# Digit rows of the count-matrix one-hots read from a PSUM bank, count groups on three banks instead of four

## The chip, the cores and the metric

The kernel runs on one core of one Trainium2 chip. The metric is the device time of one execution in microseconds (us), the median of three runs.

## What is computed

A residual network of four graph layers over 12500 nodes with 128 features and 200000 edges. Each layer's result is added to its input and normalised by rows:

```python
x = layernorm(x + L0(x, src, dst))              # mean over incoming edges, one product, relu
x = layernorm(x + L1(x, edge_index))            # two complex layers; each: product, relu,
                                                #   w[0]*h + sum_k w[1+k] * h[nbrs[:, k]]  (32 neighbours)
x = layernorm(x + L2(x, src, dst, edge_type))   # attention over edges with 200 relations
x = layernorm(x + L3(x, src, dst))              # two graph convolutions of a single start row

def L1_neighbours(src, dst, N):
    nodes, nbr = concat([src, dst]), concat([dst, src])
    order = lexsort((nbr, nodes))
    return nbr[order].reshape(N, 2 * E // N)    # sorted edge ends, cut into N rows of 32
```

The change lies in the second layer, L1, whose neighbour sum `sum_k h[nbrs[:, k]]` is taken twice with the same 32 neighbours per node, once for a complex `h` (its real and its imaginary part) and once for the next layer's real input.

## The kernel before, in words

Nodes are held in 98 tiles of 128. The program is written by hand, engine by engine: every engine has one instruction stream in a fixed order, and semaphores tie the streams together. No scheduler moves anything.

**Two ways to sum neighbours.** For some node tiles the neighbours' rows are gathered by GpSimd's indirect DMAs and added on VectorE. For the others the sum is a matrix product: for a tile a count matrix is built (how often node *m* is a neighbour of node *n*, 12544 x 128, in bf16), and TensorE multiplies it with all node rows, which lie in SBUF split into three bf16 pieces (`split`, 384 columns). In the first window (L1's first layer) 52 tiles are summed by products (`DENSE`) and 46 by gathers.

**How a count matrix is built.** A tile has 32 groups of neighbour entries (`GROUPS`). An entry is cut into a low digit (its last seven bits) and a high digit. For each group `b`:
- `hot_vector` (VectorE) makes one-hots. Once in four groups a `tensor_tensor` (L1399) compares four groups' low digits with `iota_quad`, a row 0..127 with each number four times (512 bf16). For each group a `tensor_scalar` (L1404) compares a row of 392 bf16 numbers, `high_iota`, with the group's high digit, one number per partition. Both rows stand in SBUF: `iota_quad` as a tensor of its own, `high_iota` in the room of `b1`. Before a tile's first group four small instructions (L1388 to L1394) cut out the digits. The one-hots of groups of four stand in two buffers each, so VectorE is at most eight groups ahead of TensorE.
- `count_tensor` (TensorE, L1412) multiplies low and high one-hots into a PSUM bank, one group to a bank, four banks in turn (`count_bank`): group `b` waits until the group four before it was copied out (`counted`).
- `count_scalar` (ScalarE, L1418) copies the 392 columns as bf16 into the tile's count matrix. There are two such matrices, in turn. A tile's first copy waits until the product with the matrix two tiles earlier is done.

**The order of the work.** In `first_tensor` one step of a counter `now` issues one count group for 34 groups ahead and then 3 or 4 of the 98 products (`dense_tensor`, L1426) of the present tile; so do the first 1664 steps (`ROUND`: 52 tiles of 32 groups), called **stretch A** here. The matrices also go to DRAM. In the next 1664 steps, **stretch B**, they come back in reverse order and are multiplied with the imaginary parts, whose `split` is loaded by two large DMAs at the turn from A to B. On VectorE `first_vector` follows the same counter, five groups further ahead (`HOT_AHEAD` 39): one-hots, sums of finished products (L1539 to L1543), gathered batches where a table puts them (`first_batch`, L1484 `tensor_reduce` over four buffers, then L1487), and the end of each finished tile (L1564 to L1611, spread over 35 steps). In B the VectorE stream also has the relation scores of the third layer woven in (L1725, L1727).

**Gathers.** GpSimd's stream in the first window is nothing but indirect DMAs (`first_round`, L1462): batches of four rows per node, for 23 tiles ("folded") followed by four more DMAs that add into the same four buffers, issued after the first four have landed. Five buffers (`FIRST_SLOTS`) bound how far GpSimd runs ahead of L1484.

**The second window** (L1's second layer, real input) multiplies the 52 stored matrices again and builds 18 more (`BUILT`) at its end: 576 groups, **the tail** here, with the same `hot_vector`, `count_tensor` and `count_scalar`. Its gathers (L1756, reduced at L1769) are 28 tiles.

`codes_gpsimd` and `codes_vector` make `high_iota` and the high digit's offset once, before the first group.

## Time and profile before

| | |
|---|---|
| median of three runs | 9962.77 us (9959.43 to 9967.66) |
| span of the profiled execution | 9952.3 us |
| own time of that execution | not listed beside the span; the median is 10.5 us above the span |
| busy, of the span | PE 78%, PEld 61%, DVE 80%, ACT 60%, POOL 70% |
| mean granted TensorE clock | 0.742 of full |
| stretch A (first to last count group) | 2695.7 to 3845.7 us |
| stretch B, to the end of the first window | to about 4961 us |
| tail of the second window | about 5930 to 6340 us |

PE is TensorE's products, PEld its weight loads (beside the products), DVE is VectorE, ACT ScalarE, POOL GpSimd, SP SyncE. Busy time is the union of an engine's instructions: two that overlap by some tens of ns count once, so a group's busy time can be below its count times its mean. Shares of busy time over the whole span say little here, since every stage has another limit; the rows below are of the stages that the change touches.

### The profile page before, as it was taken

The page shows a single profiled execution, that of the slowest core. Times are in us where ns is not written, and L with a number is a line of the kernel's source. Part 1 is how long each engine was busy: PE and PEld are TensorE (multiplying, and loading weights), DVE is VectorE, ACT ScalarE, POOL GpSimd, SP SyncE. Part 2 cuts the span into 40 slices and gives each one's busy share as a digit, 9 for nine tenths or more (in the row PEclk, how much of TensorE's full clock was granted, in tenths as well). Part 3 has the DMA queues.
Part 4 walks back from the last instruction along what each step waited for, and adds up shares of the span by engine and source line. Part 5 has one row for each costly group of instructions (what it writes and reads, how often), then busy time and mean ns, then how long its engine had stood idle before and what let it go on. Part 6 is the DMA issues. An engine that isn't in the chain of part 4 may idle for free.

```text
span 9952.3 us, 178573 instructions
## 1 busy us (share of the span) xinstructions
PE 7715.9 (78%) x39865; PEld 6093.7 (61%) x39865; DVE 7995.6 (80%) x24833; ACT 5948.5 (60%) x18344; POOL 6964.8 (70%) x7476
## 2 busy tenths in 40 slices
PE   4444444554799998998898999888888888848887
PEld 3333444444477777777677777666666666636665
DVE  7776666666888887999867778788888888899999
ACT  6777777777977773111100016688888888846665
POOL 0377777777188887777678876566666666649994
PEclk6555555556899999999899999855565555557776
DMA  2322222222688888877766652322222222210000
GB/s 52 52 53 54 52 53 53 53 52 59 219 242 242 239 236 270 288 286 284 249 239 224 229 203 61 80 50 49 50 50 49 50 49 50 49 27 1 1 1 27
DMA packets 530134, 1151.52 MB, mean 116 GB/s; under 512 B 147135, under 2 KB 398211, under 8 KB 508751
## 3 DMA queue, kind: packets, MB, share of 16 engines
q0 software_dynamic: 241872, 477.23, 20.3%
q10 hardware_dynamic: 22752, 517.02, 13.2%
q1 hardware_dynamic: 264478, 145.85, 5.6%
q8 instruction: 363, 5.95, 0.2%
q14 instruction: 669, 5.47, 0.2%
HBM read 886.72 MB, written 259.31 MB: 115 GB/s over the span
## 4 chain that ended last, share of the span: by engine, by line
DVE 24%; PE 23%; POOL 22%; issue 13%; ACT 12%; DVEq 2%; DMA 2%; SPq 1%; ACTq 0%; POOLq 0%
POOL onehot L2198 10%; PE bank L1426 8%; POOL step_data L1756 7%; ACT bank_tile L1188 3%; POOL step_data L1462 3%; PE bank_tile L2055 3%; DVE keys L1484 2%; DVE keys L1112 2%; PE bank L1052 2%; ACT onehot L1041 2%; DVE keys L1121 2%; POOL gather_ring L1462 2%; ACT onehot L1039 2%; PE bank_tile L2065 2%; DVE keys L2035 2%
## 5 line engine op out<-in xcount | busy, mean ns | idle before, releaser
L1027 POOL DMA_INDIRECT gather_ring<-mean_rows,step_data x1660 | 1596.7, 962 | 745.9 <-issue 324.8
L1052 PE MATMUL bank<-gather_ring,onehot 128*128 128x130 f32 x3320 | 946.2, 449 | 1131.9 <-DVE arena L1085 960.8
L1426 PE MATMUL bank<-arena 128*128 128x384 bf16 x8526 | 1639.1, 332 | 29.6 <-DMA arena<-split_out 26.4
L1426 PE MATMUL bank<-arena,keys 128*128 128x384 bf16 x8526 | 1627.1, 331 | 10.9 <-DMA arena<-split_im 10.9
L1052 PEld LDWEIGHTS bank<-gather_ring,onehot 128*128 128x128 f32 x3320 | 793.7, 301 | 1278.4 <-issue 1048.7
L1426 PEld LDWEIGHTS bank<-arena 128*128 128x128 bf16 x8526 | 1180.7, 139 | 297.8 <-issue 58.8
L1426 PEld LDWEIGHTS bank<-arena,keys 128*128 128x128 bf16 x8526 | 1178.9, 139 | 272.2 <-issue 36.9
L1756 POOL DMA_INDIRECT step_data<-next_rows,window_idx x896 | 1045.2, 1167 | 349.4 <-issue 264.0
L1462 POOL DMA_INDIRECT step_data<-hidden,window_idx x888 | 1064.6, 1199 | 297.7 <-issue 264.0
L1979 POOL DMA_INDIRECT gather_ring<-attention_rows,step_data x834 | 786.6, 943 | 436.1 <-PE bank_tile L2055 224.4
L1979 POOL DMA_INDIRECT keys<-attention_rows,step_data x826 | 779.5, 944 | 384.8 <-PE bank_tile L2055 223.4
L2198 POOL TENSOR_SCALAR onehot<-iota_row,step_data 128x128 f32<-128x128 f32 x1660 | 960.2, 603 | 0.0
L1039 ACT ACTIVATE onehot<-iota_row,step_data 128x128 f32<-128x128 f32 x1660 | 644.2, 388 | 436.0 <-PE bank L1052 410.4
L2226 ACT ACTIVATE gather_ring<-gather_ring,window_idx 128x128 f32<-128x128 f32 x1660 | 666.0, 401 | 295.7 <-DVE gather_ring L2209 269.5
L1462 POOL DMA_INDIRECT gather_ring<-hidden,window_idx x584 | 693.7, 1188 | 177.9 <-issue 175.8
L1085 DVE TENSOR_TENSOR arena<-arena,bank 128x130 f32 x1660 | 482.1, 290 | 404.2 <-DVE arena L1085 230.8
L2209 DVE SCALAR_TENSOR_TENSOR gather_ring<-first_row,keys,l3b 128x128 f32<-128x128 f32 x1660 | 710.8, 428 | 0.2
L1041 ACT ACTIVATE onehot<-onehot,ones 128x128 f32<-128x128 f32 x1660 | 666.6, 402 | 53.8
L2097 ACT ACTIVATE step_small<-arena,step_small 128x1 f32 x1660 | 491.3, 296 | 313.2 <-DVE step_small L2025 286.6
L2065 PE MATMUL bank_tile<-ident,keys 128*128 128x128 f32 x1328 | 580.0, 437 | 123.4 <-DVE keys L2035 116.8
L1217 ACT ACTIVATE small<-small,eps 128x1 f32<-128x1 f32 x392 | 120.6, 308 | 894.7 <-DVE small L1213 883.2
L2017 DVE SCALAR_TENSOR_TENSOR arena<-arena,step_small,bank_tile 128x129 f32 x1328 | 465.5, 351 | 206.8 <-ACT step_small L2097 99.8
(350 smaller groups left out, 20262.2 us busy)
## 6 DMA issues: line engine op xcount, KB each, us to landing
keys<-count_rows ACTq DMA_DIRECT2D x50, 3136.0 KB
arena<-count_rows ACTq DMA_DIRECT2D x50, 3136.0 KB
count_rows<-arena ACTq DMA_DIRECT2D x26, 3136.0 KB
count_rows<-keys ACTq DMA_DIRECT2D x26, 3136.0 KB
gather_ring<-mean_rows,step_data POOLq DMA_INDIRECT x1660
step_data<-next_rows,window_idx POOLq DMA_INDIRECT x896
step_data<-hidden,window_idx POOLq DMA_INDIRECT x888
gather_ring<-attention_rows,step_data POOLq DMA_INDIRECT x834
```

What stands on the lines that cost most here:

```text
L1027: e.indirect_dma_start(ring_at(rings.slot(name, i), SUM_COLS, SUMS - 1), None, rows, bass.IndirectOffsetOnAxis(src_idx[:, i:i + 1], 0), bo ...
L1039: e.activation(h, iota_row[:, :], ACT.Abs, bias=dst_local[:, j:j + 1], scale=-1.0).then_inc(hot_made)
L1041: e.activation(h, h, ACT.Relu, bias=ones[:, 0:1], scale=-1.0).then_inc(hot_made)
L1052: e.matmul(pass_bank[i % N_SUM_BANKS][:, 0:SUMS], onehot[:, i % STEP_SLOTS, :], ring_at(rings.slot(name, i), SUM_COLS, SUMS), start=True, ...
L1426: m = e.matmul(pass_bank[n % 2][:, 0:SPLIT_COLS], counts[t % 2][:, :, h], split[:, h, :], start=(h == 0), stop=(h == NODE_TILES - 1))
L1462: e.indirect_dma_start(first_rows(i)[:, a, :], None, hidden1, bass.IndirectOffsetOnAxis(gather_idx[:, k * GATHERED + j:k * GATHERED + j + ...
L1756: e.indirect_dma_start(batch_rows[:, i % BATCH_SLOTS, r, :], None, next_rows, bass.IndirectOffsetOnAxis(gather_idx[:, at:at + 1], 0), boun ...
L1979: e.indirect_dma_start(attention_row(j), None, attention_rows, bass.IndirectOffsetOnAxis(src_idx[:, j:j + 1], 0), bounds_check=None).then_inc(
L2065: e.transpose(turned_part(j), logit[:, s, :], ident[:, :]).then_inc(a_logit_turned)
L2198: e.tensor_scalar(onehot[:, j % CONV_SLOTS, :], iota_row[:, :], dst_local[:, j:j + 1], None, ALU.is_equal).then_inc(hot_made)
L2209: e.scalar_tensor_tensor(lines[:, j % CONV_SLOTS, :], first_row[:, :], edge_coef[:, j:j + 1], l3b1[:, :], ALU.mult, ALU.add).then_inc(conv ...
L2226: e.activation(messages[:, j % CONV_SLOTS, :], lines[:, j % CONV_SLOTS, :], ACT.Relu, scale=edge_norm[:, j:j + 1]).then_inc(conv_messages)
```

## The change

All eight PSUM banks become one tensor, and the names of banks point into it as before. Bank 2, which was a count bank, now holds the two rows of digits: the 512 bf16 of `iota_quad` in its first 256 words and the 392 bf16 of `high_iota` in the next 196. They are written once, by two copies of 4-byte words in `codes_vector`. L1399's and L1404's comparisons read them there instead of in SBUF. The count groups rotate through three banks instead of four, and a group waits for the group three before it.

```diff
-    pass_bank = [stack.enter_context(nc.psum_tensor(f"bank{i}", [P, 512], F32)) for i in range(4)]
-    tile_banks = stack.enter_context(nc.psum_tensor("bank_tile", [P, LANE // 2], F32))
+    banks = stack.enter_context(nc.psum_tensor("banks", [P, BANKS * BANK_WORDS], F32))
+    pass_bank = [banks[:, i * BANK_WORDS:(i + 1) * BANK_WORDS] for i in range(4)]
+    tile_banks = banks[:, 4 * BANK_WORDS:]
...
-    high_iota = b1[:, 0:GROUP_COLS // 2].bitcast(BF16)
+    high_iota_made = b1[:, 0:GROUP_COLS // 2]
...
-    count_bank = [pass_bank[2], pass_bank[3], tile_bank[0], tile_bank[1]]
+    iota_words = banks[:, 2 * BANK_WORDS:3 * BANK_WORDS]
+    low_iota = iota_words[:, 0:P * HOT_GROUPS // 2].bitcast(BF16).rearrange("p (w c) -> p w c", c=HOT_GROUPS)
+    high_iota = iota_words[:, P * HOT_GROUPS // 2:P * HOT_GROUPS // 2 + GROUP_COLS // 2].bitcast(BF16)
+    count_bank = [pass_bank[3], tile_bank[0], tile_bank[1]]
...
-        e.tensor_copy(high_iota, high_iota_int).then_inc(codes_made)
+        e.tensor_copy(iota_words[:, 0:P * HOT_GROUPS // 2],
+                      iota_quad[:, :, :].rearrange("p w c -> p (w c)").bitcast(F32)).then_inc(codes_made)
+        e.tensor_copy(high_iota_made.bitcast(BF16), high_iota_int).then_inc(codes_made)
         e.tensor_scalar(quad_int, quad_int, 5, None, ALU.logical_shift_right).then_inc(codes_made)
-        e.wait_ge(codes_made, 2)
+        e.wait_ge(codes_made, 3)
+        e.tensor_copy(iota_words[:, P * HOT_GROUPS // 2:P * HOT_GROUPS // 2 + GROUP_COLS // 2],
+                      high_iota_made).then_inc(codes_made)
...
-                iota_quad[:, :, :],
-                ALU.is_equal).then_inc(lows_made)
+                low_iota, ALU.is_equal).then_inc(lows_made)
...
-        if b >= 4:
-            e.wait_ge(counted, b - 3)
+        if b >= len(count_bank):
+            e.wait_ge(counted, b - len(count_bank) + 1)
...
-        e.matmul(count_bank[b % 4][:, 0:GROUP_COLS], low_hot[c % 2][:, :, i], high_hot[b >= ROUND][c % 2][:, i, :],
+        e.matmul(count_bank[b % len(count_bank)][:, 0:GROUP_COLS], low_hot[c % 2][:, :, i], high_hot[b >= ROUND][c % 2][:, i, :],
```

No engine's order changes but for two instructions more on VectorE (DVE), ahead of the first count group. Before, `codes_vector` and the first groups stood so (`b` is the room of `b1`, `arena` and `small` hold digits and temporaries, `window_idx` the entries):

```order
L1367 CAST b<-arena 128x392
L1368 TENSOR_SCALAR arena<-arena 128x1
L1370 TENSOR_SCALAR small<-arena 128x1
L1388 TENSOR_SCALAR small<-window_idx 128x32
L1390 CAST arena<-small 128x32
L1392 TENSOR_SCALAR small<-window_idx 128x32
L1394 TENSOR_SCALAR arena<-small 128x32
L1399 TENSOR_TENSOR onehot<-arena,iota_quad 128x512
L1404 TENSOR_SCALAR keys<-b,arena 128x392 x4
```

With the change the same place reads (`banks` is PSUM; line numbers are those of the changed kernel, L1408 and L1412 its comparisons):

```order
L1372 COPY banks<-iota_quad 128x256
L1374 CAST b<-arena 128x392
L1375 TENSOR_SCALAR arena<-arena 128x1
L1377 COPY banks<-b 128x196
L1379 TENSOR_SCALAR small<-arena 128x1
L1397 TENSOR_SCALAR small<-window_idx 128x32
L1399 CAST arena<-small 128x32
L1401 TENSOR_SCALAR small<-window_idx 128x32
L1403 TENSOR_SCALAR arena<-small 128x32
L1408 TENSOR_TENSOR onehot<-arena,banks 128x512
L1412 TENSOR_SCALAR keys<-banks,arena 128x392 x4
```

Two copies into PSUM have come in, and the comparisons' source has moved from `iota_quad` and `b` to `banks`; nothing else has moved.

## Rows read from the trace of the kernel before

**Rows 1.** Busy by stretches of 100 us: stretch, PE, PEld, DVE, ACT, POOL busy (xinstructions), PEclk, DMA, GB/s.
```profile
2900.00:3000.00 100.00, 98.63 (x600) 79.06 (x599) 84.07 (x253) 71.89 (x156) 80.80 (x64) 1.00 0.83 236
3400.00:3500.00 100.00, 99.68 (x607) 79.78 (x606) 84.17 (x258) 72.01 (x157) 80.93 (x63) 1.00 0.84 251
3500.00:3600.00 100.00, 95.64 (x570) 74.87 (x569) 80.42 (x247) 68.20 (x148) 80.78 (x63) 0.98 0.80 229
4200.00:4300.00 100.00, 89.73 (x523) 72.80 (x522) 95.52 (x162) 11.70 (x35) 77.91 (x73) 0.97 0.82 295
```
**Rows 2.** Waits in stretch A: who waited for whom, us in total, times, longest.
```profile
DVE onehot L1399 <- PE bank_tile L1412: 177.6, 192, 3.2
ACT arena L1418 <- PE bank L1426: 40.2, 25, 2.3
ACT keys L1418 <- PE bank L1426: 37.4, 25, 2.1
PE bank L1412 <- DVE keys L1404: 9.0, 22, 0.8
PE bank_tile L1412 <- DVE keys L1404: 3.4, 2, 3.2
```
**Rows 3.** Groups of instructions in A: busy, mean ns | idle before, by releaser.
```profile
L1462 POOL DMA_INDIRECT step_data<-hidden,window_idx x431 | 558.8, 1297 | 142.5 <-issue 129.8 <-DMA step_data<-hidden,window_idx 11.7 <-DVE keys L1484 0.6
L1462 POOL DMA_INDIRECT gather_ring<-hidden,window_idx x288 | 371.9, 1291 | 87.7 <-issue 87.4 <-DVE keys L1484 0.3
L1404 DVE TENSOR_SCALAR keys<-b,arena 128x392 bf16<-128x392 bf16 x1650 | 468.8, 336 | 0.0
L1399 DVE TENSOR_TENSOR onehot<-arena,iota_quad 128x512 bf16<-128x512 bf16 x412 | 174.4, 423 | 181.2 <-PE bank_tile L1412 177.6
L1487 DVE TENSOR_TENSOR step_data<-step_data,keys 128x256 f32<-128x256 f32 x66 | 28.5, 432 | 2.3
L1584 DVE TENSOR_TENSOR wide_few<-bank_tile,b 128x256 f32<-128x256 f32 x22 | 9.1, 414 | 3.6 <-PE bank_tile L1708 3.6
```
**Rows 4.** DVE groups over the whole span that show rates by width.
```profile
L612 DVE TENSOR_TENSOR keys<-arena 125x1024 bf16<-125x1024 bf16 x200 | 133.6, 686 | 23.2 <-PE bank L651 23.2
L1120 DVE TENSOR_TENSOR keys<-keys,bank_tile 128x1024 f32<-128x1024 f32 x174 | 215.0, 1236 | 134.5 <-ACT bank_tile L1188 134.5
L1111 DVE TENSOR_TENSOR keys<-keys,bank_tile 128x2048 f32<-128x2048 f32 x103 | 235.7, 2289 | 132.5 <-ACT bank_tile L1188 132.5
```
**Rows 5.** Timeline of DVE: start us, us, instruction; runs of L1404 in A, one later L2044.
```profile
2802.42 1.01 DVE L1404 TENSOR_SCALAR keys<-b,arena 128x392 bf16<-128x392 bf16 x4
2803.82 0.32 DVE L1404 TENSOR_SCALAR keys<-b,arena 128x392 bf16<-128x392 bf16 x1
2806.43 1.19 DVE L1404 TENSOR_SCALAR keys<-b,arena 128x392 bf16<-128x392 bf16 x4
...
7007.37 0.25 DVE L2044 TENSOR_SCALAR keys<-iota_half,step_data 128x128 bf16<-128x128 bf16 x1
```
**Rows 6.** Timeline of ACT, PEld and PE where a tile's first counts are copied.
```profile
3002.58 0.89 ACT L1418 ACTIVATE arena<-bank 128x392 bf16<-128x392 f32 x2 [1.46 <-PE bank L1426]
3002.87 0.11 PEld L1412 LDWEIGHTS bank_tile<-keys,onehot 128*128 128x128 bf16 x1
3003.03 0.33 PE L1412 MATMUL bank_tile<-keys,onehot 128*128 128x392 bf16 x1
```
**Rows 7.** Timeline of POOL at the turn from A to B, DVE waiting meanwhile.
```profile
3860.46 1.08 POOL L1462 DMA_INDIRECT step_data<-hidden,window_idx  x1 [0.30 <-issue]
3864.37 0.95 POOL L1462 DMA_INDIRECT step_data<-hidden,window_idx  x1 [0.30 <-issue]
3865.62 1.58 POOL L1462 DMA_INDIRECT step_data<-hidden,window_idx  x1 [0.30 <-issue]
3873.06 1.01 POOL L1462 DMA_INDIRECT step_data<-hidden,window_idx  x1 [0.31 <-issue]
```
**Rows 8.** Waits from 3840 to 4000 us.
```profile
DVE keys L1484 <- DMA gather_ring<-hidden,window_idx: 23.5, 1, 23.5
DVE keys L1484 <- DMA step_data<-hidden,window_idx: 8.7, 2, 7.4
DVE step_data L1484 <- DMA gather_ring<-hidden,window_idx: 5.2, 1, 5.2
```
**Rows 9.** Waits in the tail, 5930 to 6340 us, and there the group of L1404.
```profile
DVE onehot L1399 <- PE bank_tile L1412: 70.2, 73, 2.1
ACT arena L1418 <- PE bank L1426: 23.0, 9, 11.3
ACT keys L1418 <- PE bank L1426: 13.1, 9, 1.5
PE bank L1412 <- DVE gather_ring L1404: 1.6, 4, 0.4
...
L1404 DVE TENSOR_SCALAR gather_ring<-b,arena 128x392 bf16<-128x392 bf16 x574 | 164.6, 328 | 0.0
```
**Rows 10.** DVE's first instructions of the counts, and what PE's first product waited for.
```profile
2693.06 0.36 DVE L1367 CAST b<-arena 128x392 bf16<-128x392 int32 x1 [1.56 <-POOL arena L1361]
2708.87 1.01 DVE L1404 TENSOR_SCALAR keys<-b,arena 128x392 bf16<-128x392 bf16 x4
2711.48 1.15 PE L1426 MATMUL bank<-arena 128*128 128x384 bf16 x3 [2.15 <-DMA arena<-split_re]
```

More of the change, by code:

```diff
@@ L38 @@
 LOAD_COLS = EDGES // LOAD_PARTS
+BANKS, BANK_WORDS = 8, 512
 PIECES = 3
@@ L337, in program @@
     first_row = sb("first_row", [P, D])
-    pass_bank = [stack.enter_context(nc.psum_tensor(f"bank{i}", [P, 512], F32)) for i in range(4)]
-    tile_banks = stack.enter_context(nc.psum_tensor("bank_tile", [P, LANE // 2], F32))
-    tile_bank = [tile_banks[:, i * 512:(i + 1) * 512] for i in range(4)]
+    banks = stack.enter_context(nc.psum_tensor("banks", [P, BANKS * BANK_WORDS], F32))
+    pass_bank = [banks[:, i * BANK_WORDS:(i + 1) * BANK_WORDS] for i in range(4)]
+    tile_banks = banks[:, 4 * BANK_WORDS:]
+    tile_bank = [tile_banks[:, i * BANK_WORDS:(i + 1) * BANK_WORDS] for i in range(4)]
     bank_all = pass_bank + tile_bank
@@ L1366, in codes_vector @@
         e.wait_ge(tile_end, NODE_TILES)
-        e.tensor_copy(high_iota, high_iota_int).then_inc(codes_made)
+        e.tensor_copy(iota_words[:, 0:P * HOT_GROUPS // 2],
+                      iota_quad[:, :, :].rearrange("p w c -> p (w c)").bitcast(F32)).then_inc(codes_made)
+        e.tensor_copy(high_iota_made.bitcast(BF16), high_iota_int).then_inc(codes_made)
         e.tensor_scalar(quad_int, quad_int, 5, None, ALU.logical_shift_right).then_inc(codes_made)
-        e.wait_ge(codes_made, 2)
+        e.wait_ge(codes_made, 3)
+        e.tensor_copy(iota_words[:, P * HOT_GROUPS // 2:P * HOT_GROUPS // 2 + GROUP_COLS // 2],
+                      high_iota_made).then_inc(codes_made)
         e.tensor_scalar(quad_base, quad_int, float(NODE_TILES), -float(GROUP_COLS // 2), ALU.mult,
                         ALU.add).then_inc(codes_made)
-        e.wait_ge(codes_made, 3)
+        e.wait_ge(codes_made, 5)
     DIGITS = 4
@@ L1418, in count_scalar @@
         e.activation(counts[t % 2][:, 4 * g:4 * g + 4, :],
-                     count_bank[b % 4][:, 0:GROUP_COLS].rearrange("p (q h) -> p q h", q=4), ACT.Copy).then_inc(counted)
+                     count_bank[b % len(count_bank)][:, 0:GROUP_COLS].rearrange("p (q h) -> p q h", q=4), ACT.Copy).then_inc(counted)
     def dense_tensor(e, n, t, k, half=None):
@@ L1628, in first_scalar @@
                 if b == 0:
-                    e.wait_ge(codes_made, 3)
+                    e.wait_ge(codes_made, 5)
                 count_scalar(e, b)
```

## The prediction

> **What bounds the kernel now.** I read the stretches of busy time first, to find the limit of each stage that builds counts; then the waits of those stages; then the groups for prices; then timelines at the places where an engine is released. The reader is to see three things.
>
> In stretch A, PE is the limit: 98.6 and 99.7% busy with 600 and 607 products in 100 us at a granted clock of 1.00, the upper of its two levels [rows 1]. DVE has room: it waited 177.6 us in A for PE to free a buffer of one-hots, while PE waited for DVE's one-hots only 9.0 + 3.4 = 12.4 us [rows 2]. So what DVE loses in A is free up to a point, and 177.6 us is about that point.
>
> POOL has no room in A: its 719 DMAs take 558.8 + 371.9 us, the gaps between them 129.8 + 87.4 us, and DVE's reduces hold it up for under 1 us [rows 3]. That is 1147.9 us of A's 1150.
>
> In stretch B, DVE is the limit, 95.5% busy, with PE at 89.7% [rows 1]. At the turn from A to B it stands still for 23.5 + 8.7 + 5.2 = 37.4 us, waiting for gathered rows to land [rows 8]: POOL has come to the turn without a lead, and the large loads of the turn delay the last gathers.
>
> **The change part by part.**
>
> *L1404 from PSUM.* What sets an element's price on DVE? Products of two tensors show two rates: 4-byte words cost (2289 - 1236) / 1024 = 1.03 ns each [rows 4], 2-byte ones (686 - 423) / 512 = 0.51 ns [rows 3, 4]. L1404 and its kin, one tensor and 2-byte, are faster: 392 columns in 0.32 us against 128 in 0.25 us is about 0.27 ns each [rows 5]. Reading from PSUM adds nothing to the start: 256 columns took 414 ns with PSUM (L1584), 432 without (L1487) [rows 3]. But no row reads 2-byte words out of PSUM. The bounds are therefore 0.27 ns (nothing changes) and 1.03 ns (one word at a time). I take 0.51, the rate at which 2-byte words already go where one read path serves one tensor, and because no PSUM row runs faster than its SBUF kin. An L1404 then lasts 392 x 0.24 = about 95 ns longer. Part comes back: an undisturbed run of four takes 1.01 us, others 1.19 [rows 5]; the group's mean own time is 468.8 / 1650 = 284 ns against 253 [rows 3, 5]. If the excess is contention with POOL, it goes. From 284 to 253 + 95 = 348 ns, times 1650: +106 us of DVE work in A.
>
> The Trainium skill ("SBUF — State Buffer", § Who interferes with whom) says that a one-source VectorE instruction which uses both of its ports and a GpSimd instruction block each other for a whole instruction, and that one with a single SBUF input in its plain mode does not. The trace agrees in direction, not in size: runs stretch by up to 0.2 us in four, not by a whole DMA [rows 5].
>
> *L1399 from PSUM.* At an unchanged 0.51 ns it stays at 423 ns [rows 3]. I count nothing; the other bound is a rival below.
>
> *What 106 us do to A.* They come out of the 177.6 us of room and leave about 70 [rows 2]. PE is not held for the whole of it, but its 12.4 us of waits grow, since bursts (a reduce, a tile's end) find a thinner lead. If waits go with the inverse of the room, 12.4 x 177.6 / 70 = 31 us: +19. Bounds: 0, and the third rival.
>
> *Three banks.* The place is a tile's start. ScalarE cannot copy a new tile's first counts until an old product ends: 25 + 25 waits, 1.55 us each on average [rows 2]. Meanwhile PE goes on. In the instance shown the first copy runs from 3002.58 to 3003.08, and the fourth count's weights load at 2.87 [rows 6]. With four banks that count has a bank of its own; with three it needs the first one's, so its load slips by 3.08 - 2.87 = 0.21 us and a semaphore, say 0.24. Fifty times: +12 us, bounds 0 (it falls into waits that are there anyway) and 20. DVE catches up in these gaps, so I add the two terms to +28 us, not 31, for A.
>
> *POOL.* Eight DMAs undisturbed take 3873.06 - 3860.46 = 12.60 us [rows 7]; in A the mean is 1147.9 / 719 x 8 = 12.77 [rows 3]. If L1404 caused all of it, 90 eights gain 15 us. With A 28 us longer, POOL comes to the turn 43 us, some 3.4 batches, ahead; five buffers hold that.
>
> *The turn.* A lead of 43 us moves the gathers that DVE waits for in front of the large loads. Of 37.4 us I take 30 off, since batches issued during the loads still land late. DVE is B's limit, so B and all behind it come forward by that. Bounds: 0 and 37.4. Late next are the loads of the turn themselves, which PE needs.
>
> *The tail.* The same per instruction: 574 x 64 ns = 37 us out of 70.2 us of room [rows 9], PE's waits on DVE of about 2 us [rows 9] go to 5; nine and nine late copies x 0.24 = 4 us. Sum +7.
>
> *The two copies* stand ahead of the first group and cost about as much as L1367's 0.36 us each, and the first groups' one-hots come slower. PE's first product waits for a load until 2711.48, 2.15 us after its last count [rows 10]; the two copies and a few us of slower one-hots fit to within a us. Without that cover it would be about 2 us. I count 0.
>
> **Sum:** +28 - 30 + 7 = +5 us on the profiled span of 9952.3, 9957 us. The runs' median lies 10.5 us above the span, so I forecast **9968 us**. A measurement of this kernel can tell about 0.2%, 20 us, from no change; this is no change.
>
> **The rivals.**
>
> 1. *The comparisons keep their speed in PSUM* (the change doesn't slow what it moves), or their loss stays free. Then A grows by the banks alone, +10, POOL's lead is 15 + 10 us, and if that suffices to bring the gathers ahead of the loads, the turn gives up to 37. With +4 in the tail: -23, 9940 us. For: PE's waits on DVE are small now. Against: no PSUM row runs above 1.03 ns per word [rows 4]; a lead of two batches covers one or two of the waits.
>
> 2. *L1399 goes one element at a time.* With one of two sources in PSUM the pairing could be lost: 512 x 0.52 = 266 ns more, 412 times, is 110 us. With 106 that passes the room by 38 us; DVE becomes A's limit: 38 us and the 25 or so of leftover waits, +63. The turn gives 37, the tail (143 more such, 38 us + 37 against 70) +20. Sum +46 to +55: about 10015 us. It decides as soon as DVE's added work passes 177.6 us. For: every PSUM row here is one word at a time, though all are of 4 bytes. Against: L1399 has two tensors already and pairs them, so it needs no path that PSUM lacks.
>
> The Trainium skill ("VectorE: DVE Perf Modes", § The perf-mode tier table) lists `tensor_tensor` with any PSUM operand at its plain rate, and a `tensor_scalar` there at half of its SBUF rate. By that table this rival would be the outcome; no row shows such an operand.
>
> 3. *PE's clock.* In the one stretch of A with more waits than the rest, PE is 95.6% busy, the clock reads 0.98, and 570 products run instead of some 601 [rows 1]: about 5 us lost in 100. If thinner room makes all eleven stretches like that, A grows by 55, the turn gives 35, the tail costs 15: +35, 9998 us.
>
> 4. *L1404 goes one element at a time too.* 392 x 0.76 = 298 ns - 31 = 267 ns x 1650 = 440 us, 263 over the room: A +285, tail +95, turn -37: about 10300 us.
>
> **How the numbers follow.** Forecast 0.60 (its own range 9947 to 9993 from the bounds of the turn, of the banks and of PE's waits; 0.46 of it within 0.2%, 0.12 above, 0.02 below); rival 1 0.15 (faster), rival 2 0.12, rival 3 0.09, rival 4 0.04 (slower). That gives faster 0.17, same 0.46, slower 0.37. For eight in ten the range reaches from rival 1's 9940 over rivals 3 and 2 to 10025.
>
> **What would show it.** Right: the comparison of 392 columns at about 0.40 to 0.43 us alone, runs of four at about 1.4 us with little spread; the wait of the 512-column comparison for PE in A near 70 us; POOL's eights near 12.6; the waits of L1484 for DMAs at the turn under 10 us; A about 28 us longer, B about 30 shorter. Wrong: a 392-column comparison at 0.32 or above 0.6 us, a 512-column one near 0.69 us, DVE never waiting for PE in A, or POOL's eights shorter than 12.5. The forecast fails if the turn's wait stays although POOL is ahead, or if PE's waits on DVE in A pass 60 us.

## The result, and the profile after

The changed kernel takes **9989.11 us** (median of 12 runs, 9985.31 to 9994.98) against 9967.15 us of the kernel before on the same chip (12 runs, 9959.43 to 9972.88): a ratio of 1.0022, 95% interval [1.0014, 1.0029]. That is 22 us slower, inside the range, 21 us above the forecast and just past the 20 us that the prediction called no change. The forecast of 9968 us stood on the first three of the twelve runs before (9962.77 us); as a change, +5 us was forecast and +22 measured.

The two profiled executions differ by more, 9983.5 against 9952.3 us of span. The changed one's own time is 9985.31 us, 1.8 us above its span; if the same holds for the one of before, that one was some 13 us faster than its median, the changed one 4. So 9 of the 31 us between the spans belong to the executions, not to the change. Since the tail hardly differs between executions of like kernels and A by some us (below), most of the scatter lies in what is between them.

**The comparisons.** All instructions of the two comparisons in the changed kernel (duration in ns min/median/max, first and last start in us, form):

```profile
L1412 DVE TENSOR_SCALAR keys<-banks,arena x1664: 400/414/426, 2698.2 to 3863.7; 128x392 bf16<-128x392 bf16 x185
L1412 DVE TENSOR_SCALAR gather_ring<-banks,arena x576: 399/414/422, 5940.9 to 6367.6; 128x392 bf16<-128x392 bf16 x192
L1408 DVE TENSOR_TENSOR onehot<-arena,banks x560: 383/417/423, 2697.8 to 6366.2; 128x512 bf16<-128x512 bf16 x187
```

The 392-column comparison takes 414 ns, with a spread of 26 ns where it had been 302 to 628; the 512-column one takes 417 and keeps its pairs (two elements at a time). The first and last start also give the length of a stretch. A (first to last 392-column comparison) is 3863.7 - 2698.2 = 1165.5 us, the tail 426.7. The same rows of the kernel before:

```profile
L1404 DVE TENSOR_SCALAR keys<-b,arena x1664: 302/316/628, 2695.1 to 3841.9; 128x392 bf16<-128x392 bf16 x185
L1404 DVE TENSOR_SCALAR gather_ring<-b,arena x576: 292/315/552, 5929.4 to 6335.9; 128x392 bf16<-128x392 bf16 x192
```

That is 1146.8 and 406.5 us. So A has grown by **19**, the tail by **20**, and from the end of A to the tail the time has shrunk by 10 (2087.5 to 2077.2; kernels that change nothing there scatter by as much, as the table below shows).

**Stretch A.** Waits from 2720 to 3870 us, for [rows 2]:

```profile
DVE onehot L1408 <- PE banks L1420: 83.4, 105, 3.2
ACT arena L1426 <- PE banks L1434: 42.2, 25, 2.7
PEld banks L1420 <- ACT arena L1426: 29.0, 53, 1.1
PE banks L1420 <- DVE keys L1412: 19.0, 43, 0.8
PEld banks L1420 <- ACT keys L1426: 18.8, 46, 0.8
```

DVE's room has fallen from 177.6 to 83.4 us; PE's waits for it have gone from 12.4 to 19.0; weight loads wait 29.0 + 18.8 = 47.8 us for ScalarE's copies, where it was some 15 before.

**POOL.** Its groups from 2720 to 3820 us (busy, mean ns | idle before):

```profile
L1470 POOL DMA_INDIRECT step_data<-hidden,window_idx x417 | 529.7, 1270 | 137.7 <-issue 123.4 <-DVE step_data L1492 5.9 <-DVE keys L1492 4.7
L1470 POOL DMA_INDIRECT gather_ring<-hidden,window_idx x275 | 347.8, 1265 | 86.6 <-issue 82.0 <-DVE step_data L1492 2.7 <-DVE keys L1492 2.0
```

A DMA takes 1270 and 1265 ns instead of 1297 and 1291 [rows 3]. With the gaps called issue, eight cost (529.7 + 347.8 + 123.4 + 82.0) / 692 x 8 = 12.52 us instead of 12.77, and POOL now waits for DVE to free buffers: it is ahead.

**The turn.** The timeline of the changed kernel there, on PE, DVE and POOL:

```profile
3894.73 9.76 PE L1434 MATMUL banks<-arena,keys 128*128 128x384 bf16 x49 [8.50 <-DMA arena<-split_im]
...
3915.10 0.29 DVE L1563 COPY step_data<-banks 128x128 f32<-128x128 f32 x1 [20.87 <-PE banks L1434]
...
3920.48 1.01 POOL L1470 DMA_INDIRECT step_data<-hidden,window_idx  x1 [22.92 <-DVE keys L1492]
```

The waits for gathered rows [rows 8] are gone, but a new one stands in their place. PE waits 8.50 us for the rows of `split_im`, as it did in the kernel before:

```profile
3873.43 10.02 PE L1426 MATMUL bank<-arena,keys 128*128 128x384 bf16 x49 [8.73 <-DMA arena<-split_im]
```

DVE then waits 20.87 us for the product that PE started late (L1563 takes up a half sum), and POOL, its five buffers full, 22.92 us for DVE. Between these two kinds of wait, 37.4 - 20.9 = 16.5 us are won. DVE also waits some 3 us more for an earlier product (L1547), so its work gains less: in the 100 us after the end of A it is busy for 66.4 us instead of 55.2, 11 us more.

**The tail.** Waits from 5960 to 6400 us, for [rows 9]:

```profile
POOL step_data L1764 <- DVE gather_ring L1777: 62.5, 31, 3.0
ACT small L1222 <- DVE small L1218: 54.0, 21, 6.6
DVE onehot L1408 <- PE banks L1420: 39.6, 46, 1.2
PEld banks L1420 <- ACT arena L1426: 15.1, 17, 1.8
PEld banks L1420 <- ACT keys L1426: 14.3, 17, 1.8
PE banks L1420 <- ACT arena L1426: 9.8, 9, 1.5
PE banks L1420 <- ACT keys L1426: 9.0, 8, 1.5
```

PE waits little for DVE (2.3 us), but 9.8 + 9.0 = 18.8 us for ScalarE. In the kernel before, from 5960 to 6380 us, ScalarE waited nearly as long at its small instruction, but PE hardly waited for ScalarE:

```profile
ACT small L1217 <- DVE small L1213: 47.0, 20, 6.6
PE bank_tile L1412 <- ACT arena L1418: 2.0, 5, 0.4
PE bank_tile L1412 <- ACT keys L1418: 1.5, 4, 0.4
```

One instance in the timeline of the changed kernel shows how:

```profile
6118.53 0.17 DVE L1218 BATCH_NORM_AGGREGATE small<-small 128x2 f32<-128x6 f32 x1
...
6118.73 0.29 ACT L1222 ACTIVATE small<-small,eps 128x1 f32<-128x1 f32 x1 [2.65 <-DVE small L1218]
...
6118.93 1.64 ACT L1426 ACTIVATE keys<-banks 128x392 bf16<-128x392 f32 x4
...
6119.47 0.36 PE L1420 MATMUL banks<-gather_ring,onehot 128*128 128x392 bf16 x1 [1.47 <-ACT keys L1426]
```

Once in a tile ScalarE takes a root (`norm_std`, L1222) for the tile's normalisation, and its stream is in order. DVE's statistics for it (L1218) stand behind a reduce of 1.96 us and the one-hots. ScalarE stands for 2.65 us, three full banks wait for their copies behind it, and PE stops because no bank is free. In the kernel before ScalarE stood there too (2.26 us at the same place), with one bank more. So the first **theory** was: the 22 us come from three banks, which run out whenever ScalarE stands (*banks*). The **rival**: DVE's added work costs them, whatever the number of banks (*comparisons*).

### The profile page after: what moved, and what is told of

Same layout as the page of the kernel before. It is cut to its first block, busy times and chain, and to the rows that moved or that the text cites. A ratio compares the mean times of both kernels' runs of the same rounds, so it can differ in the third digit from the quotient of the medians.

```text
span 9983.5 us, 178575 instructions
## 1 busy us (share of the span) xinstructions
PE 7724.2 (77%) x39865; PEld 6075.8 (61%) x39865; DVE 8163.8 (82%) x24835; ACT 5957.0 (60%) x18344; POOL 6963.6 (70%) x7476
## 3 DMA queue, kind: packets, MB, share of 16 engines
q0 software_dynamic: 241872, 477.23, 19.8%
## 4 chain that ended last, share of the span: by engine, by line
DVE 28%; PE 27%; POOL 15%; ACT 13%; issue 12%; DVEq 2%; DMA 2%; SPq 1%; ACTq 0%; POOLq 0%
PE banks L1434 11%; POOL onehot L2206 9%; POOL step_data L1764 6%; PE banks L2063 4%; ACT banks L1193 3%; DVE keys L1492 3%; PE banks L1420 3%; PE banks L2073 2%; PE banks L1057 2%; DVE keys L1117 2%; ACT onehot L1046 2%; DVE keys L1126 2%; ACT onehot L1044 2%; DVE keys L2043 2%; DVE step_small L2037 2%
## 5 line engine op out<-in xcount | busy, mean ns | idle before, releaser
L1057 PE MATMUL banks<-gather_ring,onehot 128*128 128x130 f32 x3320 | 955.2, 450 | 1125.0 <-DVE arena L1090 939.5
L1434 PE MATMUL banks<-arena 128*128 128x384 bf16 x8526 | 1632.8, 331 | 28.1 <-DMA arena<-split_out 26.2
L1434 PE MATMUL banks<-arena,keys 128*128 128x384 bf16 x8526 | 1623.4, 330 | 10.8 <-DMA arena<-split_im 10.8
L1057 PEld LDWEIGHTS banks<-gather_ring,onehot 128*128 128x128 f32 x3320 | 794.3, 301 | 1279.1 <-issue 1022.3
L1434 PEld LDWEIGHTS banks<-arena 128*128 128x128 bf16 x8526 | 1180.5, 139 | 288.0 <-issue 52.0
L1434 PEld LDWEIGHTS banks<-arena,keys 128*128 128x128 bf16 x8526 | 1178.2, 139 | 267.3 <-issue 33.3
L2244 PE MATMUL banks<-gather_ring,onehot 128*128 128x128 f32 x3320 | 851.7, 388 | 227.8 <-ACT gather_ring L2234 139.0
L2244 PEld LDWEIGHTS banks<-gather_ring,onehot 128*128 128x128 f32 x3320 | 643.8, 243 | 435.8 <-DVE arena L2227 208.4
L2073 PE MATMUL banks<-ident,keys 128*128 128x128 f32 x1660 | 724.4, 436 | 157.5 <-DVE keys L2043 148.3
L1090 DVE TENSOR_TENSOR arena<-arena,banks 128x130 f32 x1660 | 482.5, 291 | 407.6 <-DVE arena L1090 230.7
L2025 DVE SCALAR_TENSOR_TENSOR arena<-arena,step_small,banks 128x129 f32 x1660 | 582.1, 351 | 257.6 <-ACT step_small L2105 121.4
```

The costliest lines, as they stand in the source:

```text
L1057: e.matmul(pass_bank[i % N_SUM_BANKS][:, 0:SUMS], onehot[:, i % STEP_SLOTS, :], ring_at(rings.slot(name, i), SUM_COLS, SUMS), start=True, ...
L1434: m = e.matmul(pass_bank[n % 2][:, 0:SPLIT_COLS], counts[t % 2][:, :, h], split[:, h, :], start=(h == 0), stop=(h == NODE_TILES - 1))
L2073: e.transpose(turned_part(j), logit[:, s, :], ident[:, :]).then_inc(a_logit_turned)
L2244: e.matmul(bank_all[j % CONV_SLOTS][:, 0:D], onehot[:, j % CONV_SLOTS, :], messages[:, j % CONV_SLOTS, :], start=True, stop=True).then_inc ...
```

## The experiments

Time is the median; the kernel before ran beside each on the same chip (9957.64 us beside the first four kernels, 9958.93 beside the next four, 9965.46 beside the last four), so ratios to it are compared; the changed kernel's own row is from the first comparison, beside 9967.15. Each kernel has 10 to 12 runs, number 12 has six. A and tail are first to last start of the 392-column comparison, as above, and "between" is from the end of A to the start of the tail; all three are read from one profiled execution each.

| kernel | time, us | ratio to before, interval | A | between | tail |
|---|---|---|---|---|---|
| before | | 1 | 1146.8 | 2087.5 | 406.5 |
| changed | 9989.11 | 1.0022 [1.0014, 1.0029] | 1165.5 | 2077.2 | 426.7 |
| 1 three banks alone | 9968.24 | 1.0014 [1.0005, 1.0023] | 1149.2 | 2074.2 | 417.6 |
| 2 changed, four banks | 9974.42 | 1.0016 [1.0007, 1.0025] | 1162.7 | 2083.9 | 418.0 |
| 3 before, one end bank | 9966.11 | 1.0008 [0.9999, 1.0017] | 1151.0 | 2101.4 | 406.7 |
| 4 changed, late root | 9954.52 | 0.9999 [0.9990, 1.0008] | 1163.8 | 2070.5 | 403.3 |
| 5 low row only | 9959.91 | 1.0001 [0.9992, 1.0010] | 1146.5 | 2078.3 | 418.2 |
| 6 high row only | 9981.71 | 1.0025 [1.0016, 1.0035] | 1167.9 | 2072.3 | 427.0 |
| 7 before, late root | 9944.69 | 0.9987 [0.9978, 0.9996] | 1145.3 | 2085.5 | 394.2 |
| 8 changed, late root, short lead | 9948.75 | 0.9989 [0.9980, 0.9998] | 1160.3 | 2080.1 | 399.8 |
| 9 changed, no turn load | 9974.00 | 1.0008 [0.9999, 1.0017] | 1165.4 | 2062.8 | 426.3 |
| 10 before, no turn load | 9954.44 | 0.9988 [0.9979, 0.9997] | 1149.1 | 2083.0 | 406.5 |
| 11 before, late root, short lead | 9950.19 | 0.9984 [0.9975, 0.9993] | 1154.7 | 2087.7 | 394.0 |
| 12 low row, late root, short lead | 9934.83 | 0.9967 [0.9955, 0.9979] | 1138.5 | 2090.1 | 392.9 |

Kernels whose tail is built alike agree in it: 406.5, 406.7, 406.5 (before, 3, 10) and 426.7, 427.0, 426.3 (changed, 6, 9). The tail can be read from one profile; differences of some us in A cannot, and differences of 10 us in what is between cannot either (before, 3 and 10, with the same count groups and rows, have 2083.0 to 2101.4).

### 1 to 3. The banks and the rows apart

Three banks alone, in the kernel before:

```diff
-    count_bank = [pass_bank[2], pass_bank[3], tile_bank[0], tile_bank[1]]
+    count_bank = [pass_bank[3], tile_bank[0], tile_bank[1]]
...
-            e.wait_ge(counted, b - 3)
+            e.wait_ge(counted, b - 2)
...
```

> The kernel before with one part of the change alone: three count banks instead of four, both rows of digits still in SBUF. Theory 'banks' (with three banks PE stops whenever ScalarE stands once per tile, in A for the old product and in the tail for norm_std; that is most of the loss): in the tail PE waits for ScalarE's copies 10 to 20 us in all (7.6 + 3.5 before), and the tail grows from 404 us by 8 to 16; A grows from 1150 us by 8 to 15; DVE's 392-column comparison stays at 0.30 us, and the turn gives back at most 15 us because A is longer. Time 9970 to 9990 us. Rival 'comparisons' (only the slower comparisons cost): A and the tail stay within 4 us of before, time 9960 to 9972 us.

The changed kernel with four banks; the fourth comes from the tiles' ends:

```diff
-    count_bank = [pass_bank[3], tile_bank[0], tile_bank[1]]
-    end_bank = [tile_bank[2], tile_bank[3]]
+    count_bank = [pass_bank[3], tile_bank[0], tile_bank[1], tile_bank[2]]
+    end_bank = [tile_bank[3]]
...
-                if q >= 2:
-                    e.wait_ge(tile_c_copied, lap(1, q - 2))
+                if q >= 1:
+                    e.wait_ge(tile_c_copied, lap(1, q - 1))
...
```

> The changed kernel with four count banks again; the bank comes from the ends of the tiles, which use one bank instead of two. Both rows of digits stay in PSUM. Theory 'banks': PE's waits for ScalarE fall back to what they were before (22 us in A's window, about 11 us in the tail), A is 1150 to 1160 us, the tail 404 to 412, the turn still shows no waits for gathers in L1492; time 9950 to 9970 us. Rival 'comparisons': the 392-column comparison is still 0.41 us, so A stays near 1168 us, the tail near 423, and the time near 9989.

And as its control the second half of that edit alone, in the kernel before:

> A control for the run with four banks: the kernel before with one bank for the ends of the tiles instead of two, nothing else. Tiles begin their ends 12 groups apart and need the bank for 9, so both theories expect the time of the kernel before, 9967 us within 6. If it is slower, the one bank costs something and that is taken off the run with four banks.

Measured: neither theory holds alone. In the tail each half costs 11 us (417.6 and 418.0 against 406.5 and 406.7), and together they cost 20. In A three banks cost next to nothing (1149.2), while the rows in PSUM cost 12 (1162.7 against the control's 1151.0; with three banks 16, 1165.5 against 1149.2). The waits at the turn, first with three banks alone:

```profile
3891.70 1.98 DVE L1484 TENSOR_REDUCE keys<-step_data 128x256 f32<-128x1024 f32 x1 [23.96 <-DMA step_data<-hidden,window_idx]
```

There the long wait for gathers still stands; with the rows in PSUM and four banks the other wait does:

```profile
3909.85 0.29 DVE L1563 COPY step_data<-banks 128x128 f32<-128x128 f32 x1 [20.87 <-PE banks L1434]
```

So it goes with the rows which of the two waits stands there. What the rows gain at the turn is not shown: with three banks alone DVE waits 24.0 + 1.4 = 25.4 us for gathers instead of 37.4, and the stretch between A and the tail is as short as the changed kernel's (2074.2 and 2077.2 us). The control is 8 us above the kernel before in the median, with an interval that reaches 0.9999; what the single end bank costs stays open, and the run with four banks is read by its stretches, not its total.

### 4. ScalarE's root later in the second window

Steps of a tile's end from the root on are moved back by four groups (4 to 8, 5 to 9, 6 to 10, 8 to 12, 9 to 13, 11 to 15, 13 to 17):

```diff
-END_SPACING, END_HOPS, END2_HOPS = 12, 44, 16
+END_SPACING, END_HOPS, END2_HOPS = 12, 44, 20
...
-            if (due_ := ending2(now, 4)) is not None:
+            if (due_ := ending2(now, 8)) is not None:
                 norm_std(e, 1, due_[0], due_[0] % 4)
...
```

> The changed kernel (three banks, rows in PSUM) with ScalarE's norm_std and all that follows it in a tile's end in the second window placed 4 groups later. Theory 'banks', in the form that ScalarE's in-order wait for DVE in norm_std makes three banks run out: in the tail PE's waits for ScalarE fall from some 48 us (29.4 at the weights' loads, 18.8 at the products) to under 20, the tail is 404 to 412 us, A is unchanged; time 9970 to 9978 us. Rival 'comparisons' (DVE's slower one-hots themselves hold the tail): the tail stays at 418 to 425 us and the time at 9985 to 9992.

All that the tail had lost comes back, and 3 us more: 403.3 us, with three banks and comparisons of 411 ns. PE's waits for ScalarE at the products, from 5960 to 6380 us, are nearly gone:

```profile
PE banks L1420 <- ACT arena L1426: 0.4, 2, 0.2
PE banks L1420 <- ACT keys L1426: 0.2, 1, 0.2
```

The time falls from 1.0022 to 0.9999 of the kernel before. Of the 23.4 us that the tail gains, 18.2 are these waits (18.8 before the edit). The edit moves more than the root: PE's transposes of the normalised tile, which wait for what follows the root, wait 0.6 us in the tail instead of 4.2. This run alone does not say how much of the change's cost went through the stand, since the kernel before has the stand too; run 7 does.

### 5 and 6. Which row

Only the low row in PSUM, three banks:

```diff
-    high_iota = iota_words[:, P * HOT_GROUPS // 2:P * HOT_GROUPS // 2 + GROUP_COLS // 2].bitcast(BF16)
+    high_iota = high_iota_made.bitcast(BF16)
...
```

> The changed kernel (three banks) with only the low row, that of the 512-column comparison, in PSUM; the high row, that of the 392-column one, is read from SBUF as before. Theory 'high row' (the 392-column comparison alone carries what PSUM costs and brings): the run is like the one with three banks alone: the 392-column comparison at 0.31 us, A 1146 to 1152 us, the tail 415 to 420, DVE still waits over 20 us for gathered rows at the turn; 8 to 15 us above the kernel before. Rival 'both rows' (the 512-column comparison out of PSUM changes what DVE and POOL do to each other as well): the turn's waits for gathers gone, or A 4 us or more longer than with three banks alone.

Only the high row, three banks:

```diff
-                low_iota, ALU.is_equal).then_inc(lows_made)
+                iota_quad[:, :, :], ALU.is_equal).then_inc(lows_made)
...
```

> The other half: three banks, only the high row in PSUM, the low row read from SBUF. Theory 'high row': like the whole change: the 392-column comparison at 0.41 us, A 1161 to 1168 us, the tail 423 to 429, no wait of L1492's kind for gathers above 3 us at the turn; 15 to 24 us above the kernel before. Rival 'both rows': A under 1158 us or waits for gathers of over 10 us left at the turn.

With the high row alone the whole loss is there, as the theory expected: A 1167.9, tail 427.0, 1.0025. The low row alone has A and tail of three banks alone. Run 5 and the changed kernel differ in the place of the high row only, so that row costs 19 us in A and 8.5 in the tail. At the turn the low row alone leaves one wait of 19.8 us for gathers, and the high row alone one of 21.2 us for the late product: the kind of wait goes with the high row, its length hardly.

But the low row is not neutral. POOL's first group of the kernel with the low row (A from 2720 to 3820 us), and then that with the high row:

```profile
L1468 POOL DMA_INDIRECT step_data<-hidden,window_idx x418 | 535.7, 1282 | 130.6 <-issue 126.8 <-DMA step_data<-hidden,window_idx 3.5 <-DVE keys L1490 0.3
```

```profile
L1468 POOL DMA_INDIRECT step_data<-hidden,window_idx x414 | 530.7, 1282 | 134.6 <-issue 123.7 <-DMA step_data<-hidden,window_idx 4.7 <-DVE keys L1490 3.4
```

Each gives about half: 1297 ns in SBUF (1293 to 1302 in the six kernels with both rows there), 1282 with either row in PSUM (1280 in run 12), 1270 with both (1269 to 1275 in five). For the low row that costs DVE nothing. The Trainium skill ("SBUF — State Buffer", § Who interferes with whom) says that a VectorE instruction with two SBUF inputs contends with a GpSimd instruction that reads SBUF; the low row's comparison has two inputs there before and one after, and the trace agrees, by 15 ns of the 1297 (11 against three banks alone, 1293).

The run with the low row is at 1.0001 and that with three banks alone at 1.0014, on two chips, and their intervals overlap: that the low row makes the kernel faster is not shown here.

### 7 and 8. The same edit without the change, and a shorter lead

The kernel before with the late root of run 4:

> The kernel before (four banks, rows in SBUF) with norm_std and what follows it in the second window 4 groups later, as in the run of the changed kernel. If ScalarE's in-order wait at norm_std costs what PE waits for ScalarE's copies in the tail of the kernel before (3.5 us at the products and some of the 8.6 at the weights), the tail is 398 to 403 us instead of 406 and the time 3 to 8 us shorter. Rival: four banks cover it wholly, no change within 3 us; then the whole gain of the same edit in the changed kernel was owed to three banks and slower comparisons.

The changed kernel with the late root, and count groups 33 ahead of the products instead of 34:

```diff
-DENSE_LEAD = GROUPS + 2
+DENSE_LEAD = GROUPS + 1
```

> The changed kernel with the late norm_std and, beside it, the count groups one group less ahead of the products that use them (33 instead of 34), so that ScalarE stands a group less for the old product at a tile's start. Theory 'banks' for A (PE stops at tile starts because ScalarE stands there and three banks run out): ScalarE's waits for L1434 in A fall from 82 us to 35 to 50, PE's weight loads wait for ScalarE under 25 us instead of 47, A is 1150 to 1158 us instead of 1164; time 5 to 13 us under the run with the late norm_std alone. Rival 'load' (A is longer because DVE, 92% busy, falls behind in its bursts): A stays at 1161 to 1167 us, PE's waits for L1412 stay at 19 us or grow, the time is within 4 us of that run or above it.

Both theories on the kernel before were too small: the tail falls from 406.5 to 394.2, so the stand, and what follows the root, cost 12 us of it even with four banks. The waits at PE's products for ScalarE (3.5 us) and at its transposes (2.4 us in the tail) had not shown that; the stretch's busy time does. PE, from 5960 to 6320 us, in the kernel before and then with the late root:

```profile
5960.00:6320.00 360.00, 351.88 (x2148) 280.54 (x2147) 294.34 (x1033) 244.94 (x559) 252.36 (x261) 1.00 0.25 62
```

```profile
5960.00:6320.00 360.00, 358.29 (x2213) 291.97 (x2212) 303.34 (x1062) 262.52 (x576) 249.50 (x259) 1.00 0.24 62
```

6.4 us less idle and 65 products more in the same 360 us. The late root is thus a gain of its own, which hides what the change costs in the tail: with it, the change still costs 403.3 - 394.2 = 9 us there. So of the change's 20 us in the tail the late root takes back some 11, and 9 stay.

The shorter lead cuts ScalarE's stands for the old product in A by two fifths (24.1 + 23.4 = 47.5 us instead of 80.2, from 2720 to 3842 us) and cuts the weight loads' waits from 46.7 to 32.5 us, but A falls only from 1163.8 to 1160.3, and PE's waits for DVE stay (16.8 us). In A the *comparisons* are what costs, not the banks.

### 9 and 10. The load at the turn

`split_load` for the imaginary parts loads one tile's columns of each half only:

```diff
+        if which == 1:
+            cols = slice(half * HALF_TILES * SPLIT_COLS, (half * HALF_TILES + 1) * SPLIT_COLS)
+            e.dma_start(split[:, half * HALF_TILES:half * HALF_TILES + 1, :],
+                        split_rows[1][:, cols].rearrange("p (t c) -> p t c", c=SPLIT_COLS)).then_inc(split_loaded[half], 16)
+            return
```

> The changed kernel without most of the large load at the turn: of each half of split_im one tile's columns are loaded and the rest left out, so the products of the second pass read the old rows there. Theory 'load next' (with POOL ahead, what holds the turn is PE's wait for split_im, and DVE in order behind it): PE's waits of 8.5 and 2.3 us for split_im go to under 2, DVE's wait of 20.9 us at L1563 falls to 9 to 13, the time is 8 to 14 us under the changed kernel, that is 8 to 15 us above the kernel before. Rival 'order' (DVE would wait at L1563 for the product in any case): the wait stays at 18 us or more and the time 18 to 25 us above the kernel before.

> The kernel before with the same load left out. Theory 'loads delay gathers' (the 37.4 us that DVE waits for gathered rows at the turn come from the large load that the gathers share the DMA queues with): the waits fall under 10 us and the time by 20 to 35 us. Rival 'POOL late' (POOL is simply that far behind, with or without the load): 20 us or more of waits for gathers remain, and the time falls by 10 us at most.

DVE at the turn of the changed kernel without the load:

```profile
3900.47 0.29 DVE L1568 COPY step_data<-banks 128x128 f32<-128x128 f32 x1 [7.96 <-PE banks L1434]
```

The wait that was 20.87 us is 7.96, and the ratio falls from 1.0022 to 1.0008, 14 us: with POOL ahead, the load is what is late next. In the kernel before, without the load:

```profile
3860.22 1.98 DVE L1489 TENSOR_REDUCE step_data<-gather_ring 128x256 f32<-128x1024 f32 x1 [5.07 <-DMA gather_ring<-hidden,window_idx]
...
3877.79 1.99 DVE L1489 TENSOR_REDUCE keys<-step_data 128x256 f32<-128x1024 f32 x1 [8.66 <-DMA step_data<-hidden,window_idx]
...
3896.02 1.89 DVE L1489 TENSOR_REDUCE keys<-step_data 128x256 f32<-128x1024 f32 x1 [7.87 <-DMA step_data<-hidden,window_idx]
```

21.6 us of waits for gathers stay, and 11 us are won (9965.46 to 9954.44). Of the prediction's two reasons, "the large loads delay the last gathers" is less than half: some 16 of the 37.4 us go with the load, and most is POOL being late, load or no load. How the load delays stands in POOL's timeline of the kernel before: a batch's second four DMAs wait for its first four to land, 10.16 us there, a wait that is not there without the load.

```profile
3888.00 1.63 POOL L1462 DMA_INDIRECT step_data<-hidden,window_idx  x1 [10.16 <-DMA step_data<-hidden,window_idx]
```

In the profile the gathers and the load stand on different queues (POOL issues the ones, ScalarE the other), not on shared ones as the expectation has it.

### 11 and 12. Versions that may beat both

The kernel before with the late root and the short lead, and then the same edits on run 5 (three banks, low row in PSUM):

> A version that may beat both: the kernel before with the late norm_std and, beside it, count groups 33 instead of 34 ahead. If ScalarE's stands at tile starts cost PE something with four banks too, A falls from 1146 us to 1141 to 1145, the tail from 394 to 390 to 393, and the time is 14 to 22 us under the kernel before (13 under it with the late norm_std alone). Rival: with four banks the shorter lead gives nothing, or PE waits at a tile's first product for the last copies: 8 to 13 us under the kernel before.

> A second such version: three banks, only the low row in PSUM, the late norm_std, count groups 33 ahead. If the 9 us that the run with the low row alone was better than three banks alone are real (the 512-column comparison out of PSUM leaves POOL freer, and the turn waits less), the time is 18 to 25 us under the kernel before and the turn waits under 20 us for gathers. If they were scatter of the turn, A is 1146 to 1149 us, the tail 392 to 398, the time 8 to 14 us under the kernel before.

Run 12 beats both kernels: 0.9967 of the kernel before, 31 us, where the change alone is at 1.0022. The short lead alone brought the kernel before nothing (0.9984 against 0.9987 in run 7); with three banks and the low row it pays, but not at the turn, as expected, where some 29 us of waits for gathers remain in both (20.4 + 9.3 and 22.1 + 7.3). It is in A. DVE's waits for gathered rows from 2720 to 3820 us, in run 11 and then in run 12:

```profile
DVE keys L1484 <- DMA step_data<-hidden,window_idx: 11.5, 6, 3.0
DVE keys L1484 <- DMA gather_ring<-hidden,window_idx: 7.9, 3, 4.0
```

```profile
DVE keys L1490 <- DMA step_data<-hidden,window_idx: 1.9, 1, 1.9
DVE keys L1490 <- DMA gather_ring<-hidden,window_idx: 1.1, 1, 1.1
```

POOL's DMAs over the same time, in run 11 and in run 12:

```profile
L1462 POOL DMA_INDIRECT step_data<-hidden,window_idx x412 | 536.3, 1302 | 128.3 <-issue 124.9 <-DMA step_data<-hidden,window_idx 3.1 <-DVE keys L1484 0.3
```

```profile
L1468 POOL DMA_INDIRECT step_data<-hidden,window_idx x419 | 536.2, 1280 | 130.7 <-issue 126.5 <-DMA step_data<-hidden,window_idx 3.3 <-DVE keys L1490 0.9
```

The reading is that, with PE and ScalarE faster, POOL is A's limit: with its DMAs at 1302 ns (run 11) DVE runs into missing rows, with 1280 (run 12) hardly. A is 1154.7 us in the one and 1138.5 in the other. These are single profiles, and POOL-bound ones scatter (3 and 10 waited some 15 us for gathers in A, the kernel before 5), and the low row was not run with the late root at the old lead, so this cause is argued, not shown. That run 12 is the faster one is firmer: on one chip each of its six runs lies below each of run 11's eleven (at most 9940.15 against at least 9944.95 us), though the intervals of the ratios, [0.9975, 0.9993] and [0.9955, 0.9979], meet in a narrow strip.

Run 12 also settles two questions of the tail and of A. It has three banks and a tail of 392.9 us, run 11 four banks and 394.0: once the root is late and the lead short, the missing bank costs nothing there. And run 8 differs from run 12 only in having the high row in PSUM as well: that row costs 22 us in A (1160.3 against 1138.5) and 7 in the tail (399.8 against 392.9). So the bank's 11 us in the tail came through ScalarE's stand; most of what the high row costs did not.

## Why the prediction was right and where it was not

- **L1404 from PSUM: right.** At 0.51 ns an element the comparison was to take 0.40 to 0.43 us, and it takes 0.414; rival 1 falls. Its spread went with it (in run 6 too, not in run 5), and POOL's DMAs became shorter.
- **L1399 from PSUM: right,** 417 ns against a forecast 423; rivals 2 and 4 fall. The Trainium skill ("VectorE: DVE Perf Modes", § The perf-mode tier table) puts `tensor_tensor` with a PSUM operand at its plain rate; the measurement decides, and here it stays at two elements at a time.
- **A: +28 forecast, +19 measured.** PE's waits for DVE were scaled with the inverse of the room to 31 us; the room came out as foreseen (83 against 70 us) but the waits at 19.0. The banks' +12 in A were wrong: three banks alone cost 2, and runs 5, 8 and 12 put the loss down to the high row. The rest of the 19 us lies beside those waits: from 2720 to 3820 us PE's idle time grew by 9.4 us, and its products took 1074.0 / 6433 = 167.0 ns on average instead of 1083.4 / 6550 = 165.4. The latter goes with weight loads waiting for ScalarE, but that was not isolated. The mean granted clock of that stretch reads 1.00 in both kernels, and in each stretch of 100 us from 2800 to 3800 us of the changed one, so rival 3 falls.
- **POOL: right.** 12.60 us for eight were forecast, 12.52 came, and POOL reached the turn ahead. Run 5 shows that the low row, which the prediction left out of this, gives half. One reading is off without harm: the 1147.9 us of DMAs and gaps are of 1160 us, not of A's 1150; the other 12 are POOL's wait for DMAs of its own, in the same rows.
- **The turn: -30 forecast, -16.5 in the trace's waits, -11 in DVE's idle time.** The step that failed is "of 37.4 us I take 30 off". Its own next sentence named what is late next, the loads of the turn, and gave it no price, though PE's wait for `split_im` stood in the trace of before. Run 9 prices it: 20.9 us of waiting with the load, 8.0 without. In the kernel before the load had made less than half of the gathers' waits (run 10). Three banks alone have shorter waits too, so how much of the gain POOL's lead brought stays open.
- **The tail: +7 forecast, +20 measured: the miss that decides the sign.** "Nine and nine late copies x 0.24" looked at tile starts alone. The stand that counts for the banks there is the root's: one in-order instruction on ScalarE behind DVE's reduce. In the trace of before it stood in plain sight as waits for L1213 (47.0 us in all, 2.26 in the instance above), and the prediction does not mention it. Three banks alone make it cost 11 us, and runs 4, 7 and 12 show that moving it takes that back. The other 9 go with the high row in PSUM and stay when the root is late (7 with the shorter lead too); what holds PE for them was not isolated.
- **The two copies: 0 forecast.** They take 0.43 and 0.37 us. A begins 3 us later in the changed kernel's profile, but between 2693.8 and 2698.2 us in all fourteen kernels, so no cost is shown.

From A and tail the medians should have risen by 39; they rose by 22, so some 17 us were won elsewhere. In terms: forecast +28 - 30 + 7 = +5, against +19 - 17 + 20 = +22. The -17 is what is left over, not a measurement of the turn: it is near the 16.5 us of waits, but in the profiles the stretch between A and the tail shrank by 10, and it scatters by more than that.

The class of the result, no clear change, follows from terms that were each off by 9 us or more, not all to the same side, and the stated range is 85 us wide. The mechanisms of DVE and POOL were foreseen; that the sum stayed inside the range is partly luck.

## What to carry to other kernels

An operand should be moved to PSUM instruction by instruction: here one comparison lost its faster rate, the other lost nothing, and either one made GpSimd's DMAs 1% shorter. Before buffers are taken from a ring, look for the longest stand of the engine that empties it, including small instructions of another job in the same in-order stream; moving such an instruction a few steps later can be worth as much as the buffer (here 12 us and 11 in the tail). When a stall is priced as a gain, price what is late next as well: it is in the trace of before.

## What the runs showed of the hardware that was not expected

A two-tensor bf16 comparison with one operand in PSUM keeps its rate: 417 ns for 512 elements, 425 with both in SBUF. Its indirect-DMA neighbour on GpSimd feels the difference: 1297 ns before, 1282 with that one row in PSUM. In PSUM the one-tensor comparison of 392 columns takes as long as the two-tensor one of 512, 414 and 417 ns; whether its start is dearer or its rate lower was not taken apart.
